# Group norm, 3x3 convolution and residual on one core: the variance, the root and the sum copies of a second half image put in another order

## The chip, the core and the metric

The kernel runs on one core of one Trainium2 chip, in one launch. Its time is device microseconds of that core; the times below are medians of repeated executions. PE is TensorE, DVE is VectorE, ACT is ScalarE, POOL is GpSimd and SP is SyncE. Each engine takes its instructions strictly in the order in which they are written for it, and a semaphore wait holds everything behind it on that engine.

## What is computed

For x of shape (32, 256, 64, 64) and a weight of shape (256, 256, 3, 3), all f32:

```python
def _gn(v, G=32, eps=1e-5):
    g = v.reshape(B_, G, C_ // G, H_, W_)
    m = jnp.mean(g, axis=(2, 3, 4), keepdims=True)
    s = jnp.var(g, axis=(2, 3, 4), keepdims=True)
    return ((g - m) / jnp.sqrt(s + eps)).reshape(v.shape)

x = x + conv3x3(_gn(x), weight)      # 64x64 output, zero padding of one pixel
```

The reference makes the convolution by a transform; the kernel makes it on PE.

## The kernel before

**Tiling.** An image has 256 channels (two blocks of 128 partitions, `c` = 0, 1) and is worked on in two halves of 32 rows (`h`). One half of one image is a unit, `u = 2*i + h`, 64 in all; a unit with h = 0 is called a first half here, one with h = 1 a second half. Vertically a fast algorithm with six points turns four output rows into six products. The points are handled as four items: pair A and pair B (two points each), and the two end points, called point 0 (`E0`) and point 5 (`E5`). DVE makes each item in f32 in `item` (two buffers in turn). ACT then writes its fp16 coarse half to `v_hi` (`high`, L305) and minus it to `v_lo` (`minus_high`, L301), and POOL sends a DMA that adds the f32 item to `v_lo` (L253), which leaves the fine half. PE needs both halves, and makes three products of each item: coarse by coarse, fine by coarse and coarse by fine weights.

**PE per unit, in this order.** Pair A, then pair B (L515): for each point b = 0, 1 and each output block c = 0, 1 a group of 18 matmuls into one PSUM bank. Between b = 0 and b = 1 ACT must have copied the bank out (`copy_first`, L311, to `extra`). Then `inner` and `outer` (L530), the products of the end points; between them ACT copies banks out (`keep_inner`, L326 and L327, to `first`), `outer` waits for that. Where pair A or B is done, ACT copies the bank as the pair's sum (`copy_sum`, L317, to `sumdiff`).

**DVE per unit.** `rows_end(u, 1)` makes point 5's rows (L721 to L732); in a second half `variance` (L598 to L621) and `make_gain` (L628 to L639) for the next image; `gather_pair(A)` (L740) and `add_a` (L751) bring pair A's results into `xbuf`; `rows_a` and `rows_b` (L660 to L667, L707 to L714) make the next unit's pairs; in a first half `centre` makes minus the mean; `rows_end(u + 1, 0)` makes the next unit's point 0; `gather_pair(B)`, `add_b` (L757, L758) and `gather_ends` (L766 to L773) finish the unit, and SP stores it (L190) and loads the image after next into its place (L184). A row set is written into the item buffer only when ACT has taken the coarse half of the item two before and that item's fine half has landed (`set_free`).

**Statistics of the next image.** They are made beside the unit's own work. ACT sums the four pieces in the first half (`add_up`, L262), DVE makes the mean, ACT sums squares of block 0 at the end of the first half and of block 1 at the start of the second (`square_up`, L268), DVE makes the variance, ACT the root (`root_up`, L274), DVE the gain and the shift, and ACT writes the normalised rows of the next image's first half to `xn` (`norm_edges`, L281; `norm_rows`, L284 and L288) in the second half. The last image has no such work.

**What sets the order.** It is written out by hand, in `unit` of each engine's program. The waits that matter below: `root_up` waits for the variance; the variance for both sums of squares; `copy_first(u, B, c)` for PE's first point of pair B and for `gather_pair(A)`, since both use `extra`; `copy_sum(u, A, c)` for the pair's product; `norm_rows` for the gain; `minus_high` for DVE's rows.

Of the kernel before, what the change touches and what calls it, by code (L numbers as in the profile page):

```python
# [5 lines left out]
def groupnorm_conv3x3_residual(nc: bass.Bass, x: bass.AP, weight: bass.AP, out: bass.AP):  # L6
# [27 lines left out]
    A, B, E0, E5 = range(4)  # L34
# [7 lines left out]
    with ExitStack() as ctx:  # L42
# [214 lines left out]
        def _(act):  # L257
# [72 lines left out]
            def unit(i, par, h, last=False):  # L330
# [4 lines left out]
                if h == 1 and stats:  # L335
                    square_up(i + 1, 1 - par, 1)
                    copy_first(u, A, 1)
                    root_up(i + 1)
                minus_high(u, E0)
                high(u, E0)  # L340
                if not (h == 1 and stats):
                    copy_first(u, A, 1)
                if h == 0 and stats:
                    add_up(i + 1, 1 - par, 0, 0)
                copy_sum(u, A, 0)
                if h == 1 and stats:
                    norm_edges(i + 1, 0)
                    norm_rows(i + 1, 1 - par, 0, 0)
                else:
                    minus_high(u, E5)  # L350
                    high(u, E5)
                copy_sum(u, A, 1)
                if h == 0 and stats:
                    add_up(i + 1, 1 - par, 0, 1)
                if h == 1 and stats:
                    norm_rows(i + 1, 1 - par, 0, 1)
                copy_first(u, B, 0)
                if h == 0 and stats:
                    add_up(i + 1, 1 - par, 1, 0)
                if h == 1 and stats:  # L360
                    minus_high(u, E5)
                    high(u, E5)
                copy_first(u, B, 1)
                if h == 0 and stats:
                    add_up(i + 1, 1 - par, 1, 1)
                if ahead:
# [228 lines left out]
        def _(dve):  # L595
# [199 lines left out]
            def unit(i, par, h, last=False):  # L795
                u = 2 * i + h
                stats = not last
                ahead = not (last and h == 1)
                if isinstance(u, int) and u == 0:
                    rows_end(u, 0)  # L800
                rows_end(u, 1)
                if h == 1 and stats:
                    variance(i + 1)
                    make_gain(i + 1)
                gather_pair(u, A)
                add_a(u, par, h)
                if ahead:
                    rows_a(u + 1)
                    rows_b(u + 1)
                if h == 0 and stats:  # L810
                    centre(i + 1)
                if ahead:
                    rows_end(u + 1, 0)
                gather_pair(u, B)
                add_b(u, par, h)
                if ahead:
                    gather_ends(u, par, h)
                else:
                    gather_last(u, par, h)
# [103 lines left out]
```

## Time and profile before

| | us |
|---|---|
| median of 3 runs | 2822.15 |
| lowest, highest | 2820.71, 2823.18 |
| the profiled execution | 2821.66 |
| its span | 2819.7 |
| PE busy in the span | 2697.6 (96%) |
| DVE busy | 2365.3 (84%) |
| ACT busy | 2196.5 (78%) |

The difference of 2 us between the profiled execution and its span lies ahead of the first and behind the last recorded instruction. A view of a timeline gives the start of an instruction, its duration, and in brackets the idle time of its engine right ahead of it with what ended that. On ACT and DVE successive rows overlap by about 0.1 us, and a matmul's row outlasts its slot in the array by 0.16 us; starts are therefore compared with starts. A busy engine is not the bound in itself: one reads what the engine with the least room waits for, and then what that releaser was doing.

### The profile page before, as it was taken

The page shows a single profiled execution, that of the slowest core. Times are in us where ns is not written, and L with a number is a line of the kernel's source. Part 1 is how long each engine was busy: PE and PEld are TensorE (multiplying, and loading weights), DVE is VectorE, ACT ScalarE, POOL GpSimd, SP SyncE. Part 2 cuts the span into 40 slices and gives each one's busy share as a digit, 9 for nine tenths or more (in the row PEclk, how much of TensorE's full clock was granted, in tenths as well). Part 3 has the DMA queues.
Part 4 walks back from the last instruction along what each step waited for, and adds up shares of the span by engine and source line. Part 5 has one row for each costly group of instructions (what it writes and reads, how often), then busy time and mean ns, then how long its engine had stood idle before and what let it go on. Part 6 is the DMA issues. An engine that isn't in the chain of part 4 may idle for free.

```text
span 2819.7 us, 39325 instructions
## 1 busy us (share of the span) xinstructions
PE 2697.6 (96%) x15396; PEld 1502.6 (53%) x15396; DVE 2365.3 (84%) x2355; ACT 2196.5 (78%) x2003; POOL 225.6 (8%) x272
## 2 busy tenths in 40 slices
PE   4899999999999999999999999999999999999998
PEld 2455455555555555555555555555555555555555
DVE  8788888898888888888988888888889888889887
ACT  7778787778877787877787877878777878788773
POOL 1000000000000000000000000000000000000000
PEclk7999999999999999999999999999999999999999
DMA  5665656666656656666666566566666665665653
GB/s 153 140 164 113 169 132 145 163 138 145 157 119 164 167 113 167 136 142 163 141 140 161 118 165 167 112 164 140 141 163 143 135 163 117 165 165 116 162 114 92
DMA packets 75054, 406.95 MB, mean 144 GB/s; under 512 B 8304, under 2 KB 8816, under 8 KB 41968
## 3 DMA queue, kind: packets, MB, share of 16 engines
q0 software_dynamic: 37840, 135.55, 36.1%
q1 hardware_dynamic: 37152, 270.81, 26.0%
q14 instruction: 51, 0.42, 0.0%
q8 instruction: 11, 0.18, 0.0%
HBM read 136.58 MB, written 134.22 MB: 96 GB/s over the span
## 4 chain that ended last, share of the span: by engine, by line
DVE 32%; DMA 19%; issue 12%; ACT 7%; PE 3%; DVEq 0%; SPq 0%; ACTq 0%
DMA xbuf<-in_x_dram 8%; DMA out_dram<-xbuf 6%; DMA v_lo<-item 5%; DVE first L766 4%; DVE xbuf L758 4%; DVE diff L707 3%; DVE sumdiff L740 3%; PE prod L515 2%; DVE xbuf L773 2%; DVE item L660 2%; DVE diff L721 2%; DVE item L730 2%; ACT xn L284 2%; ACT v_hi L305 2%; ACT v_lo L301 2%
## 5 line engine op out<-in xcount | busy, mean ns | idle before, releaser
L515 PE MATMUL prod<-v_hi,u_hi 128*128 128x504 f16 (+1 forms) x3072 | 1170.7, 381 | 93.7 <-ACT extra L311 61.3
L515 PE MATMUL prod<-v_lo,u_hi 128*128 128x504 f16 (+1 forms) x3072 | 1170.1, 381 | 0.0
L515 PE MATMUL prod<-v_hi,u_lo 128*128 128x504 f16 (+1 forms) x3072 | 1169.6, 381 | 0.0
L301 ACT ACTIVATE v_lo<-item 128x2048 f16<-128x2048 f32 x255 | 486.3, 1907 | 156.0 <-DVE item L667 114.3
L530 PE MATMUL prod<-v_hi,ue_hi 128*128 128x256 f16 x2048 | 558.8, 273 | 9.5 <-ACT first L327 9.1
L530 PE MATMUL prod<-v_hi,ue_lo 128*128 128x256 f16 x2048 | 558.2, 273 | 0.0
L530 PE MATMUL prod<-v_lo,ue_hi 128*128 128x256 f16 x2048 | 558.2, 273 | 0.0
L515 PEld LDWEIGHTS prod<-v_hi,u_hi 128*128 128x128 f16 x3072 | 301.3, 98 | 476.1 <-ACT extra L311 94.8
L515 PEld LDWEIGHTS prod<-v_hi,u_lo 128*128 128x128 f16 x3072 | 301.6, 98 | 365.6 <-issue 4.4
L515 PEld LDWEIGHTS prod<-v_lo,u_hi 128*128 128x128 f16 x3072 | 301.5, 98 | 350.6 <-issue 3.3
L305 ACT ACTIVATE v_hi<-item 128x2048 f16<-128x2048 f32 x255 | 485.4, 1904 | 0.0
L740 DVE SCALAR_TENSOR_TENSOR sumdiff<-sumdiff,extra 128x1024 f32<-128x1024 f32 x128 | 156.5, 1223 | 342.3 <-ACT sumdiff L317 201.0
L253 POOL DMA_DIRECT2D v_lo<-item x252 | 215.9, 857 | 2491.3 <-ACT v_lo L301 2437.5
L262 ACT ACTIVATE xbuf<-xbuf 128x2048 f32<-128x2048 f32 x128 | 244.1, 1907 | 158.6 <-DMA xbuf<-in_x_dram 158.3
L751 DVE TENSOR_TENSOR xbuf<-xbuf,sumdiff 128x4096 f32<-128x4096 f32 x64 | 283.2, 4425 | 2.2
L707 DVE TENSOR_TENSOR diff<-xn 128x4096 f32<-128x4096 f32 x64 | 282.8, 4418 | 0.0
L284 ACT ACTIVATE xn<-xbuf,shift,gain 128x2048 f32<-128x2048 f32 x128 | 263.6, 2082 | 0.0
L268 ACT ACTIVATE xn<-xbuf,negmean 128x4096 f32<-128x4096 f32 x64 | 237.3, 3708 | 1.7 <-DVE negmean L613 1.7
L530 PEld LDWEIGHTS prod<-v_hi,ue_hi 128*128 128x128 f16 x2048 | 200.3, 98 | 52.9 <-ACT first L327 22.6
L530 PEld LDWEIGHTS prod<-v_lo,ue_hi 128*128 128x128 f16 x2048 | 200.4, 98 | 29.3
L530 PEld LDWEIGHTS prod<-v_hi,ue_lo 128*128 128x128 f16 x2048 | 200.4, 98 | 23.3
L317 ACT ACTIVATE sumdiff<-prod,unsc 128x512 f32<-128x512 f32 x256 | 172.4, 673 | 45.2 <-PE prod L515 45.2
(105 smaller groups left out, 2236.7 us busy)
## 6 DMA issues: line engine op xcount, KB each, us to landing
xbuf<-in_x_dram SPq DMA_DIRECT2D x128, 1024.0 KB, 6.9
out_dram<-xbuf SPq DMA_DIRECT2D x128, 1024.0 KB, 4.2
v_lo<-item POOLq DMA_DIRECT2D x255, 512.0 KB, 5.8
xbuf<-in_L_conv_weight_dram SPq DMA_DIRECT2D x1, 1152.0 KB, 5.3
item<-in_L_conv_weight_dram SPq DMA_DIRECT2D x1, 1152.0 KB, 7.6
ue_lo<-xbuf POOLq DMA_DIRECT2D x2, 256.0 KB, 4.1
u_lo<-v_lo POOLq DMA_DIRECT2D x1, 384.0 KB, 5.0
u_lo<-sumdiff POOLq DMA_DIRECT2D x1, 384.0 KB, 7.3
```

The costliest lines, as they stand in the source:

```text
L253: pool.dma_start(v_lo[:, item_kind(n), :], item[:, n % 2, :], accum_op=ALU.add).then_inc(lo_added[item_kind(n)], 16)
L262: nc.scalar.activation(xbuf[:, par, h, c, :], xbuf[:, par, h, c, :], ACT.Copy, accum_out=sums[:, CH * h + c:CH * h + c + 1]).then_inc(sums ...
L268: nc.scalar.activation(xn[:, :, 1:HALF + 1, :].rearrange("p c r w -> p c (r w)"), xbuf[:, par, :, c, :], ACT.Square, bias=negmean[:, c:c + 1],
L284: ins = nc.scalar.activation(xn[:, c, 1:HALF + 1, :].rearrange("p r w -> p (r w)"), xbuf[:, par, h, c, :], ACT.Identity, bias=shift[:, c:c ...
L301: nc.scalar.activation(v_lo[:, k, :], item[:, k % 2, :], ACT.Copy, scale=-1.0).then_inc(nhi_ready, 1)
L305: nc.scalar.activation(v_hi[:, k, :], item[:, k % 2, :], ACT.Copy).then_inc(hi_ready, 1)
L317: nc.scalar.activation(sumdiff[:, c, :, 0, :], prod[:, PAIR_BANKS[k][c], :].rearrange("p (t w) -> p t w", w=W), ACT.Copy, scale=unsc[:, FR ...
L515: ins = nc.tensor.matmul(bank[:, :, o0:o1], w[:, 2 * k + b, col:col + P], v[:, ci, :, b, o0 + kw - 1:o1 + kw - 1], start=(b == 0 and n == ...
L530: ins = nc.tensor.matmul(bank, w[:, l, q, col:col + P], v[:, q, ci, :], start=(opens and n == 0), stop=(closes and n == 3 * CH - 1), skip_ ...
L707: nc.vector.tensor_tensor(flat[:, :, :, 1:W + 1], xn[:, :, 2:HALF + 2, :], xn[:, :, 0:HALF, :], ALU.subtract).then_inc(diff_ready, 1)
L740: nc.vector.scalar_tensor_tensor(difference, total_of, -1.0 if k == A else -2.0, doubled, ALU.mult, ALU.add).then_inc(pair_read, 1)
L751: nc.vector.tensor_tensor(xr, xr, both.unsqueeze(2).broadcast_to([P, CT, 2, 2 * W]), ALU.add).then_inc(rows_added, 1)
```

## The change

In a second half (not of the last image) and there alone:

- DVE makes the variance ahead of point 5's rows and not behind them. `make_gain` stays behind them.
- ACT takes the root behind point 0's minus and coarse half and not ahead of them.
- ACT makes point 5's minus and then pair A's second sum copy ahead of the normalised rows; before, the first block of normalised rows stood ahead of that copy, and point 5's minus and coarse half behind `copy_first(B, 0)`.
- The second block of normalised rows goes behind `copy_first(B, 0)`, and point 5's coarse half behind `copy_first(B, 1)`.

```diff
                 if h == 1 and stats:
                     square_up(i + 1, 1 - par, 1)
                     copy_first(u, A, 1)
-                    root_up(i + 1)
                 minus_high(u, E0)
                 high(u, E0)
-                if not (h == 1 and stats):
+                if h == 1 and stats:
+                    root_up(i + 1)
+                else:
                     copy_first(u, A, 1)
...
                 copy_sum(u, A, 0)
-                if h == 1 and stats:
-                    norm_edges(i + 1, 0)
-                    norm_rows(i + 1, 1 - par, 0, 0)
-                else:
-                    minus_high(u, E5)
+                minus_high(u, E5)
+                if not (h == 1 and stats):
                     high(u, E5)
                 copy_sum(u, A, 1)
...
                 if h == 1 and stats:
-                    norm_rows(i + 1, 1 - par, 0, 1)
+                    norm_edges(i + 1, 0)
+                    norm_rows(i + 1, 1 - par, 0, 0)
                 copy_first(u, B, 0)
...
                 if h == 1 and stats:
-                    minus_high(u, E5)
+                    norm_rows(i + 1, 1 - par, 0, 1)
+                copy_first(u, B, 1)
+                if h == 1 and stats:
                     high(u, E5)
-                copy_first(u, B, 1)
...
+                if h == 1 and stats:
+                    variance(i + 1)
                 rows_end(u, 1)
                 if h == 1 and stats:
-                    variance(i + 1)
                     make_gain(i + 1)
```

ACT in a second half before, from pair A's second copy of a first point (L311) to pair B's second one; L301 is a minus, L305 a coarse half, L317 a sum copy, L284 and L288 normalised rows:

```order
115 L311 ACTIVATE extra<-prod,unsc 128x512
116 L274 ACTIVATE gn<-gn 128x2
117 L301 ACTIVATE v_lo<-item 128x2048
118 L305 ACTIVATE v_hi<-item 128x2048
119 L317 ACTIVATE sumdiff<-prod,unsc 128x8x64
120 L281 ACTIVATE xn<-zrow 128x2x64
121 L284 ACTIVATE xn<-xbuf,shift,gain 128x2048
...
123 L317 ACTIVATE sumdiff<-prod,unsc 128x8x64
124 L284 ACTIVATE xn<-xbuf,shift,gain 128x2048
...
126 L311 ACTIVATE extra<-prod,unsc 128x512
127 L301 ACTIVATE v_lo<-item 128x2048
128 L305 ACTIVATE v_hi<-item 128x2048
```

The same place on ACT in the changed kernel, again from pair A's second L311:

```order
115 L311 ACTIVATE extra<-prod,unsc 128x512
116 L301 ACTIVATE v_lo<-item 128x2048
117 L305 ACTIVATE v_hi<-item 128x2048
118 L274 ACTIVATE gn<-gn 128x2
119 L317 ACTIVATE sumdiff<-prod,unsc 128x8x64
120 L301 ACTIVATE v_lo<-item 128x2048
121 L317 ACTIVATE sumdiff<-prod,unsc 128x8x64
122 L281 ACTIVATE xn<-zrow 128x2x64
123 L284 ACTIVATE xn<-xbuf,shift,gain 128x2048
...
125 L311 ACTIVATE extra<-prod,unsc 128x512
126 L284 ACTIVATE xn<-xbuf,shift,gain 128x2048
...
128 L311 ACTIVATE extra<-prod,unsc 128x512
```

The root has moved behind two long instructions, both sum copies and point 5's minus (L301) stand ahead of all normalised rows, the second block of these stands between pair B's two L311, and point 5's coarse half comes behind both.

DVE at the start of a second half before, from the last add of the unit ahead (L773) through point 5's rows (L721 to L732) and the variance (`squares` to `gn`) to the first instruction of the gain (L628):

```order
163 L773 TENSOR_TENSOR xbuf<-xbuf,first 128x2x8x32
164 L721 SCALAR_TENSOR_TENSOR diff<-diff 128x16x66
165 L729 TENSOR_TENSOR item<-diff 128x512
...
168 L732 TENSOR_TENSOR item<-diff 128x512
169 L598 STREAM_TRANSPOSE turned<-squares 128x32
...
173 L621 TENSOR_SCALAR gn<-total 128x2
174 L628 RECIPROCAL gn<-gn 128x2
```

The same place on DVE in the changed kernel:

```order
163 L773 TENSOR_TENSOR xbuf<-xbuf,first 128x2x8x32
164 L598 STREAM_TRANSPOSE turned<-squares 128x32
...
168 L621 TENSOR_SCALAR gn<-total 128x2
169 L721 SCALAR_TENSOR_TENSOR diff<-diff 128x16x66
170 L729 TENSOR_TENSOR item<-diff 128x512
...
173 L732 TENSOR_TENSOR item<-diff 128x512
174 L628 RECIPROCAL gn<-gn 128x2
```

The five instructions of the variance have changed places with the five of point 5's rows; the gain stays where it was.

## Rows read from the trace of the kernel before

**Rows 1.** The page, part 1: busy us, share of the span, instructions.
```profile
PE 2697.6 (96%) x15396; PEld 1502.6 (53%) x15396; DVE 2365.3 (84%) x2355; ACT 2196.5 (78%) x2003; POOL 225.6 (8%) x272
```

**Rows 2.** Waits on PE, 149 to 2770 us: us in total, times, longest us.
```profile
PE prod L515 <- ACT extra L311: 51.2, 30, 2.4
PE prod L530 <- ACT first L327: 9.1, 32, 1.2
```

**Rows 3.** Windows: length, busy us (count) by engine, granted clock, DMA share, GB/s.
```profile
751.76:793.36 41.60, 41.60 (x242) 23.50 (x241) 36.44 (x34) 33.69 (x32) 2.57 (x3) 1.00 0.64 149
707.62:751.76 44.14, 42.09 (x242) 23.23 (x240) 36.22 (x40) 34.16 (x33) 4.28 (x5) 1.00 0.63 145
93.50:149.40 55.90, 45.81 (x240) 24.25 (x241) 43.38 (x51) 42.13 (x39) 4.28 (x5) 0.91 0.51 115
149.40:2770.80 2621.40, 2557.40 (x14642) 1423.97 (x14641) 2220.09 (x2189) 2066.10 (x1884) 209.06 (x244) 1.00 0.63 145
```

**Rows 4.** Timeline of PE: start us, us, instruction [idle before <-releaser].
```profile
732.81 0.39 PE L515 MATMUL prod<-v_hi,u_hi 128*128 128x512 f16 x1 [1.68 <-ACT extra L311]
...
746.54 0.28 PE L530 MATMUL prod<-v_hi,ue_hi 128*128 128x256 f16 x1 [0.26 <-ACT first L327]
...
905.31 0.61 PE L515 MATMUL prod<-v_hi,u_hi 128*128 128x512 f16 x1 [2.45 <-ACT extra L311]
...
907.85 0.62 PE L515 MATMUL prod<-v_hi,u_hi 128*128 128x504 f16 x1
```

**Rows 5.** Timeline of ACT in the second half that begins at 707.62 us.
```profile
715.99 0.67 ACT L311 ACTIVATE extra<-prod,unsc 128x512 f32<-128x512 f32 x1
722.39 0.20 ACT L274 ACTIVATE gn<-gn 128x2 f32<-128x2 f32 x1 [5.73 <-DVE gn L621]
722.50 1.89 ACT L301 ACTIVATE v_lo<-item 128x2048 f16<-128x2048 f32 x1
...
726.87 2.08 ACT L284 ACTIVATE xn<-xbuf,shift,gain 128x2048 f32<-128x2048 f32 x1
...
732.08 0.68 ACT L311 ACTIVATE extra<-prod,unsc 128x512 f32<-128x512 f32 x1
...
740.46 1.91 ACT L301 ACTIVATE v_lo<-item 128x2048 f16<-128x2048 f32 x1 [3.54 <-DVE item L667]
```

**Rows 6.** Timeline of DVE in the same unit.
```profile
717.47 1.25 DVE L721 SCALAR_TENSOR_TENSOR diff<-diff 128x1056 f32<-128x1056 f32 x1
...
721.27 0.20 DVE L598 STREAM_TRANSPOSE turned<-squares 128x32 f32<-128x32 f32 x1
...
729.96 1.22 DVE L740 SCALAR_TENSOR_TENSOR sumdiff<-sumdiff,extra 128x1024 f32<-128x1024 f32 x1 [6.18 <-ACT sumdiff L317]
...
735.56 2.35 DVE L660 SCALAR_TENSOR_TENSOR item<-xn 128x1024 f32<-128x1024 f32 x2
...
740.35 4.42 DVE L707 TENSOR_TENSOR diff<-xn 128x4096 f32<-128x4096 f32 x1
```

**Rows 7.** Timeline of DVE, ACT in the next first half, from 751.79 us.
```profile
761.73 0.68 DVE L773 TENSOR_TENSOR xbuf<-xbuf,first 128x512 f32<-128x512 f32 x1
...
770.63 1.22 DVE L740 SCALAR_TENSOR_TENSOR sumdiff<-sumdiff,extra 128x1024 f32<-128x1024 f32 x1 [4.42 <-issue]
...
780.08 1.91 ACT L262 ACTIVATE xbuf<-xbuf 128x2048 f32<-128x2048 f32 x1 [3.64 <-DMA xbuf<-in_x_dram]
```

**Rows 8.** Timelines in the first second half, from 93.57 us: DVE, ACT, PE.
```profile
113.62 1.25 DVE L721 SCALAR_TENSOR_TENSOR diff<-diff 128x1056 f32<-128x1056 f32 x1
...
128.22 0.67 ACT L311 ACTIVATE extra<-prod,unsc 128x512 f32<-128x512 f32 x1
...
128.95 0.61 PE L515 MATMUL prod<-v_hi,u_hi 128*128 128x512 f16 x1 [5.54 <-ACT extra L311]
```

**Rows 9.** The fine parts' transfers (L253): whole run; that issued at 768.45 us.
```profile
DMA to landing us min/median/max: 5.7/5.8/13.2
...
DMA to landing us min/median/max: 11.3/11.3/11.3
```


## The prediction

> **What bounds the kernel now.** Start with the page's first part [rows 1]: PE is busy 96% of the span and no other engine over 84%, so the question is what PE's remaining few per cent wait for. The list of waits on PE names one releaser above all [rows 2]: L311 on ACT, `copy_first`, 51.2 us in 30 waits from 149 us on, then L327, `keep_inner`, 9.1 us in 32. The windows cut one image into its two units [rows 3]: a unit of a first half lasts 41.60 us with PE busy throughout, and the second half before it 44.14 us at the same granted clock of 1.00, so the surplus is waiting. I take 41.60 us as the floor of a unit. From 149.40 to 2770.80 us there are 61 units (31 first halves, 30 second halves): 2621.4 us against 61 x 41.60 = 2537.6, a surplus of 83.8 us. Placing it by the starts of the matmuls, 78.6 us lie in the 30 second halves and 5.1 in the first ones. The timeline of PE shows the pattern of a second half [rows 4]: 1.68 us before pair B's second pass for `copy_first(B, 0)`, then 0.27 start to start for `copy_first(B, 1)`, then 0.26 us (0.42 start to start) at the outer terms for `keep_inner`. (By starts a wait is 0.16 us longer than the idle time shown, as a matmul's row outlasts its slot.)
>
> Why is that copy late? I count from the unit's first matmul, at 707.62 us, as +0; a pass of one output half takes 18 x 0.216 = 3.9 us. ACT has the second copy of pair A done by +9 [rows 5], then does nothing until the root at +14.8, since DVE delivers the variance only then [rows 6]: DVE finishes the unit before at +9.85, computes point 5's rows until +13.65, and then the variance, which takes to +14.7. Behind the root stand, on ACT's one queue, point 0's halves, the first sum copy, the normalised rows, and only at +24.5 `copy_first(B, 0)`. PE wanted it at +23.34. 5.7 us of ACT's idle time stand right ahead of 2.5 us of PE stall.
>
> **The change, part by part.** No instruction is added or removed; PE's, POOL's and SP's orders stay.
>
> 1. *Variance ahead of point 5's rows (DVE).* The five variance instructions take 1.0 us, from 721.27 us to the root. They start at +9.85 instead of +13.65 in the first such unit, and point 5's rows end 1.0 us later, +14.65. The new wait: the variance needs ACT's second sum of squares, which ended at +8.4 [rows 5]. Once DVE runs ahead (part 4) that wait binds at about +8.5; behind it stand point 5's rows, then ACT's minus of them, all with room as shown next.
>
> 2. *Root behind point 0's halves (ACT).* These need nothing of the variance. They run from +9.0 at 1.89 us each, overlapping by 0.1 [rows 5], to +12.6. The root finds the variance there (+9.5 to +10.8). ACT's 5.7 us of idling go, and the POOL transfer of point 0's fine part goes out 6 us earlier.
>
> 3. *Second sum copy and point 5's minus ahead of the normalised rows, point 5's high half behind the last copy (ACT).* Sum copy at +12.7; minus of point 5 when its rows are there, +13.3 to +14.7, done by +15.1 to +16.5; second sum copy +15.8 at the earliest, as pair A's last product is done at 4 x 3.89 + 0.2; edges and first normalised row block (0.2 us, then 2.1 us [rows 5] and a short boundary row), done by +18.9 to +19.6. `copy_first(B, 0)` can then start with its product at +19.65 and PE needs it at +23.34: 3 us to spare in place of 1.85 us late. (It also waits until `gather_pair(A)` has read `extra`; by part 4 that is at +17.7.) The second row block ends at +22.7, `copy_first(B, 1)` runs at +23.5 (wanted at +27.2), point 5's high half ends at +26 (wanted at +31.1). Both L311 stalls go: 1.85 + 0.27 us.
>
> 4. *Who else gains.* DVE's `gather_pair(A)` waited until 729.96 us, +22.3 [rows 6], for the second sum copy; now it has it at +16.4. The next unit's rows (`rows_a`) come up at +22.1 instead of +27.9, the second of them held to +23 by the second normalised block; they end at +26.9, where ACT waited 3.5 us for them until +32.8 [rows 5]. ACT's minus, sum copy, high and second sum copy (1.8 + 0.57 + 1.8 + 0.57) then end at +31.9, held by pair B's last product, and `keep_inner` starts with its product at +33.9; PE wants it at +36.4. So the 0.42 us go too. PE's next unit begins at +41.6. In the first half, ACT's last sum waited 3.64 us for an x load [rows 7], and with late loads `keep_inner` came late there (the 5.1 us). The load follows the store, which follows DVE's last add of the image before; relative to the unit's start that add moves from +10.6 (761.73 + 0.68 us, the unit from 751.79) to about +7, so the load comes 3 us earlier. DVE still waits there for pair A's sums (4.42 us, rows 7), so DVE does not become the bound: its busy time is 36.4 and 36.2 us in units of 41.6.
>
> 5. *The first second half*, from 93.57 us, is its own case. DVE began point 5's rows at 113.62 us, `copy_first(B, 0)` came at 128.22, and PE waited 5.54 us [rows 8] and then ran some eleven matmuls at half clock (0.61 us long and more in place of 0.38, about 2 us lost; the granted clock of the whole stretch is 0.91, rows 3). With the same steps point 5's rows end at 118.4 us, the normalised block at 123.4, and the copy releases PE at 124.1: 4.9 us less of waiting, and 2 us of half clock gone with the long wait. An earlier wait of 4.6 us in this unit is untouched. Its gain: 6.8 us.
>
> The sum: 78.6 + about 4 of the 5.1 + 6.8 = 89.4 us. The profiled execution took 2821.66 us (span 2819.7), giving 2732.3; the median shown is 0.5 us above it, so **2733 us**. Were every surplus and 8 us of the first second half to go, it would be 2730; there is no way below that but the spread of runs.
>
> One rule of the Trainium skill is weighed here. What the rows show: of the 30 waits of 1.3 to 2.5 us ahead of pair B's second pass, only the longest, 2.45 us, is followed by matmuls at half clock (seven, 905.31 to 907.85 us, 1.5 us lost [rows 4]), and the granted clock over 149.40 to 2770.80 is 1.00 [rows 3]. The page "TensorE: Matmul & The Clock Gate", section "A second HAM failure mode: psum-queue depth-cycling", says that short idles between groups of matmuls which rotate through PSUM banks make the clock go back and forth. If each of the 30 waits cost such 1.5 us of slow clock beside itself, the change would give 44 us more, 2689 us; the trace disagrees, and since no unit can go below 41.60 us I give that time no chance and keep the sum.
>
> **Rivals.**
>
> *A new wait on the fine part.* Point 0's fine part of a second half was issued at +17 (724.76 us), toward the end of the image's stores and loads. Now it goes out at +11, in the middle of them, and `rows_a` of the next unit may not overwrite its buffer before it lands. Such a transfer lands after 5.8 us as a rule, after 11.3 us when it meets the loads, 13.2 at the longest [rows 9]. I take 11.3 to 12, +23: DVE waits 1 us at +22. From that wait to the start of `keep_inner` lie 4.8 us of rows and 4.8 us of ACT, and it must start by +35.1, so the wait may last to +25.5. A landing within 14.6 us costs nothing; each us beyond costs 31. At 15.4 us, 25 us come back: 2758.
>
> *The change does not reach the copy.* From the end of point 5's rows to `copy_first(B, 0)` done lie a minus, a sum copy, edges and a block, and the copy: 1.8 + 0.57 + 2.5 + 0.73 = 5.6 us. So if DVE ended these rows after +17.7, 3 us later than in part 3 (the squares or the unit before slip), the copy would be late again. At 1.06 us late in each unit, half of the two L311 waits (2.12 x 30 = 64 us) and half of part 5 come back, 35 us: 2768 us. Against it: DVE waited 6.18 us in this unit [rows 6], which absorbs such a slip.
>
> *Slower than before.* The same landing, longer: beyond 14.6 + 2.6 = 17.2 us each second half loses more at the outer terms than the 2.6 us that it gains. At 18 us: (18 - 17.2) x 30 = 24 us above before, 2846 us. It decides from 17.2 us, 4 us over the longest of 252 landings; against it also that stores and loads are no more bytes than before.
>
> **How the numbers follow.** Forecast (PE without stalls, 2729 to 2737) 0.82; new wait on the fine part (2740 to 2790) 0.09; copy not reached (2755 to 2790) 0.04; slower 0.03; unforeseen within 0.2% 0.02. The first alone holds 0.82, but if one stall of the 0.4 us sort stays in every second half, 12 us come back, so the range goes from 2727 to 2752. A measurement of this kernel can tell about 0.2% (5.6 us) from no change: faster 0.95, same 0.02, slower 0.03.
>
> **What would show it.** In the profile after: second halves of 41.6 us; no L311 row on PE from 149 us on, and the L327 row gone or under 1 us; the root on ACT without idle time before it; minus of point 5 with a short wait for DVE's L732; DVE waiting about 1 us for ACT's L268 ahead of the variance, and 2 to 3 us ahead of L740. Wrong would be a PE wait on L327 of over 1 us in each unit together with a DVE wait on the v_lo DMA at L660 (the fine part), or L311 still there.

## The result, and the profile after

| | before | after |
|---|---|---|
| median, us | 2822.15 | 2734.12 |
| lowest, highest | 2820.71, 2823.18 | 2733.81, 2736.29 |
| span of the profiled execution | 2819.7 | 2732.3 |

The changed kernel takes 0.9691 of the time before (95% interval 0.9669 to 0.9713), 88.0 us less. The forecast was 2733 us.

The page after, part 1 (busy us, share of the span, instructions) and the first line of part 4 (the chain that ended last, shares by engine), answers to [rows 1]:

```profile
PE 2676.5 (98%) x15396; PEld 1509.5 (55%) x15396; DVE 2364.7 (87%) x2355; ACT 2209.7 (81%) x2003; POOL 225.6 (8%) x272
...
PE 91%; DVE 4%; DMA 3%; ACT 2%; issue 1%; DVEq 0%; ACTq 0%; SPq 0%
```

DVE's and ACT's busy times are what they were (ACT 13 us more, of 2200): no work went, only waiting. PE now carries 91% of the chain by itself. Before, the same two lines of the page had PE at 3%, and three kinds of transfer in the chain:

```profile
DVE 32%; DMA 19%; issue 12%; ACT 7%; PE 3%; DVEq 0%; SPq 0%; ACTq 0%
DMA xbuf<-in_x_dram 8%; DMA out_dram<-xbuf 6%; DMA v_lo<-item 5%; DVE first L766 4%; DVE xbuf L758 4%; DVE diff L707 3%; DVE sumdiff L740 3%; PE prod L515 2%; DVE xbuf L773 2%; DVE item L660 2%; DVE diff L721 2%; DVE item L730 2%; ACT xn L284 2%; ACT v_hi L305 2%; ACT v_lo L301 2%
```

(The chain could be followed back to 765 us only, so these shares sum to 73%.)

The waits on PE from 149 to 2700 us (total, times, longest) stand against [rows 2]:

```profile
PE prod L530 <- ACT first L327: 1.3, 1, 1.3
PE prod L515 <- ACT extra L311: 0.2, 1, 0.2
```

60.3 us in 62 waits became 1.5 us in two, and both lie in one unit, the first half of the second image. The windows after (length, busy us by engine, granted clock, DMA share, GB/s) show a first half, the second half ahead of it, the first second half, and the unit behind that, as [rows 3] did for all but the last:

```profile
727.60:769.20 41.60, 41.60 (x242) 23.48 (x241) 34.72 (x33) 33.93 (x33) 2.57 (x3) 1.00 0.66 150
685.99:727.60 41.61, 41.61 (x242) 23.50 (x241) 37.46 (x40) 34.39 (x31) 4.28 (x5) 1.00 0.67 153
93.50:143.13 49.63, 44.34 (x241) 23.60 (x240) 41.33 (x49) 42.60 (x40) 4.28 (x5) 0.93 0.58 131
143.13:186.58 43.45, 41.95 (x242) 23.32 (x241) 36.35 (x35) 33.95 (x32) 2.57 (x3) 1.00 0.63 144
```

By the starts of the matmuls all 30 later second halves last 41.60 us, and the surpluses over 41.60 compare so:

| surplus, us | forecast gain | before | after | gain |
|---|---|---|---|---|
| 30 second halves (units 3 to 61) | 78.6 | 78.6 | 0.0 | 78.6 |
| 30 first halves (units 4 to 62) | about 4, with unit 2 | 4.85 | 0.63 | 4.2 |
| units 0 to 2 (the start) | 6.8 | 23.15 | 18.9 | 4.2 |

The sum is 87.0 us, against 87.4 us by the spans; the rest lies ahead of unit 0. The miss is in the last row.

A second half after, ACT's timeline; the unit's first matmul starts at 686.03 us (+0), as it did at 707.62 in [rows 5]:

```profile
696.77 1.90 ACT L305 ACTIVATE v_hi<-item 128x2048 f16<-128x2048 f32 x1
698.57 0.19 ACT L274 ACTIVATE gn<-gn 128x2 f32<-128x2 f32 x1
698.66 0.68 ACT L317 ACTIVATE sumdiff<-prod,unsc 128x512 f32<-128x512 f32 x1
700.00 1.91 ACT L301 ACTIVATE v_lo<-item 128x2048 f16<-128x2048 f32 x1 [0.66 <-DVE item L732]
701.82 0.67 ACT L317 ACTIVATE sumdiff<-prod,unsc 128x512 f32<-128x512 f32 x1
...
705.68 0.69 ACT L311 ACTIVATE extra<-prod,unsc 128x512 f32<-128x512 f32 x1 [0.68 <-PE prod L515]
```

The root (L274) stands between two long instructions with no idle time in brackets. `copy_first(B, 0)` starts at +19.65, held by its own product on PE and by nothing else; the forecast said +19.65. DVE in the same unit, against [rows 6]:

```profile
694.48 0.69 DVE L773 TENSOR_TENSOR xbuf<-xbuf,first 128x512 f32<-128x512 f32 x1
695.08 0.20 DVE L598 STREAM_TRANSPOSE turned<-squares 128x32 f32<-128x32 f32 x1
...
702.58 1.23 DVE L740 SCALAR_TENSOR_TENSOR sumdiff<-sumdiff,extra 128x1024 f32<-128x1024 f32 x1 [1.55 <-ACT sumdiff L317]
...
709.39 2.36 DVE L660 SCALAR_TENSOR_TENSOR item<-xn 128x1024 f32<-128x1024 f32 x2 [1.12 <-DMA v_lo<-item]
```

and POOL, which had sent the fine part of point 0 that L660 waited for:

```profile
697.24 0.86 POOL L253 DMA_DIRECT2D v_lo<-item  x1 [8.35 <-ACT v_lo L301]
```

`gather_pair(A)` runs at +16.55 in place of +22.3. The fine part was issued at +11.2 and let DVE go on at +23.4, 12.15 us later: the 1.1 us wait of the rival, at its size. The variance has no wait of its own ahead of it; DVE came to it at +9.05, after the squares, not ahead of them.

### The profile page after: what moved, and what is told of

The parts are those of the page before. It is cut to its first block, busy times and chain, and to the rows that moved or that the text cites. A ratio compares the mean times of both kernels' runs of the same rounds, so it can differ in the third digit from the quotient of the medians.

```text
span 2732.3 us, 39325 instructions
## 1 busy us (share of the span) xinstructions
PE 2676.5 (98%) x15396; PEld 1509.5 (55%) x15396; DVE 2364.7 (87%) x2355; ACT 2209.7 (81%) x2003; POOL 225.6 (8%) x272
## 4 chain that ended last, share of the span: by engine, by line
PE 91%; DVE 4%; DMA 3%; ACT 2%; issue 1%; DVEq 0%; ACTq 0%; SPq 0%
PE prod L515 68%; PE prod L530 23%; DMA v_lo<-item 1%; DMA xbuf<-in_x_dram 1%; DMA out_dram<-xbuf 1%; DVE xbuf L758 0%; ACT v_lo L301 0%; DVE first L766 0%; ACT xbuf L262 0%; DVE sumdiff L740 0%; DMA xbuf<-in_L_conv_weight_dram 0%; DVE item L660 0%; DVE diff L707 0%; ACT v_hi L305 0%; PE prod L575 0%
## 5 line engine op out<-in xcount | busy, mean ns | idle before, releaser
L301 ACT ACTIVATE v_lo<-item 128x2048 f16<-128x2048 f32 x255 | 485.6, 1904 | 102.0 <-DVE item L667 74.7
L305 ACT ACTIVATE v_hi<-item 128x2048 f16<-128x2048 f32 x255 | 484.7, 1901 | 0.0
L253 POOL DMA_DIRECT2D v_lo<-item x252 | 215.8, 857 | 2403.5 <-ACT v_lo L301 2343.3
L262 ACT ACTIVATE xbuf<-xbuf 128x2048 f32<-128x2048 f32 x128 | 244.3, 1909 | 133.3 <-DMA xbuf<-in_x_dram 133.0
L311 ACT ACTIVATE extra<-prod,unsc 128x512 f32<-128x512 f32 x256 | 173.9, 679 | 114.3 <-PE prod L515 113.6
L284 ACT ACTIVATE xn<-xbuf,shift,gain 128x2048 f32<-128x2048 f32 x128 | 263.5, 2082 | 0.0
L530 PEld LDWEIGHTS prod<-v_lo,ue_hi 128*128 128x128 f16 x2048 | 200.2, 98 | 30.2
L530 PEld LDWEIGHTS prod<-v_hi,ue_lo 128*128 128x128 f16 x2048 | 200.1, 98 | 23.4
## 6 DMA issues: line engine op xcount, KB each, us to landing
xbuf<-in_x_dram SPq DMA_DIRECT2D x128, 1024.0 KB, 10.5
```

Of the source, the lines that this page charges most:

```text
L253: pool.dma_start(v_lo[:, item_kind(n), :], item[:, n % 2, :], accum_op=ALU.add).then_inc(lo_added[item_kind(n)], 16)
L262: nc.scalar.activation(xbuf[:, par, h, c, :], xbuf[:, par, h, c, :], ACT.Copy, accum_out=sums[:, CH * h + c:CH * h + c + 1]).then_inc(sums ...
L284: ins = nc.scalar.activation(xn[:, c, 1:HALF + 1, :].rearrange("p r w -> p (r w)"), xbuf[:, par, h, c, :], ACT.Identity, bias=shift[:, c:c ...
L301: nc.scalar.activation(v_lo[:, k, :], item[:, k % 2, :], ACT.Copy, scale=-1.0).then_inc(nhi_ready, 1)
L305: nc.scalar.activation(v_hi[:, k, :], item[:, k % 2, :], ACT.Copy).then_inc(hi_ready, 1)
L311: nc.scalar.activation(extra[:, c, :], prod[:, PAIR_BANKS[k][c], :], ACT.Copy, scale=unsc[:, TWICE_A if k == A else FOUR_B, c:c + 1]).then ...
```

## The experiments

Times are medians. A ratio is to the kernel before, timed with the same chip; a gain in us is against 2822.15 us. Times with a + are from the first matmul of their unit, as medians over the units of the middle of the run. Extra lines in an edit shift the line numbers of the rows by one to three.

### One part at a time

**The variance alone**, on the kernel before:

```diff
-                rows_end(u, 1)
                 if h == 1 and stats:
                     variance(i + 1)
+                rows_end(u, 1)
+                if h == 1 and stats:
                     make_gain(i + 1)
```

> The kernel before with one edit: the variance ahead of point 5's rows on DVE; ACT as before. Theory (loop): before, the time of a second half is set by a loop of DVE and ACT (unit finished on DVE, variance, root, ACT's queue up to the second sum copy, gather_pair(A), next rows), which is 2.6 us longer per image than PE's own work; any single cut of it by more than 2.6 us gives the whole gain. Here the root comes at about +10.8 instead of +14.8 (+ counts from the unit's first matmul), copy_first(B, 0) starts at about +20.5 instead of +24.5 and is wanted at +23.3: about 2737 us. The fine part of point 0 goes out at +13 into the loads, lands at about +25, which leaves keep_inner 0.6 us, so up to 2750 us. Rival (additive): each part brings its own share of the 88 us, and the shares of this run, of e3 and of e4 sum to 88; about 2790 us here.

2739.38 us (2738.61 to 2743.89), ratio 0.971 (0.9693 to 0.9726). This one step gives 83 of the 88 us. PE's waits from 149 us on, all of them:

```profile
PE prod L530 <- ACT first L327: 2.3, 3, 1.3
```

ACT still idles 57.1 us ahead of the root, 1.8 us in each second half, and it costs nothing: `copy_first(B, 0)` is at +21.17, and PE wants it at +23.34.

**ACT's parts without the variance** (the changed kernel with DVE's order of before, the diff above turned round):

> The changed kernel with the variance back behind point 5's rows on DVE: ACT's edits alone. Loop theory: root at +14.8 with 2 us of idle ACT ahead of it, second sum copy at about +17.8 instead of +21.6, copy_first(B, 0) at +20.3, wanted at +23.3: the whole gain but for about 1 us in the first second half, 2735 to 2738 us. Additive rival: the 88 us less what e1 brings.

2735.75 us (2734.97 to 2735.87), ratio 0.969 (0.9674 to 0.9707). So ACT's parts alone give the gain as well, and the two halves of the change, 83 and 86 us, don't add up.

**The root alone**, on the kernel before:

```diff
                     copy_first(u, A, 1)
-                    root_up(i + 1)
                 minus_high(u, E0)
                 high(u, E0)
-                if not (h == 1 and stats):
+                if h == 1 and stats:
+                    root_up(i + 1)
+                else:
                     copy_first(u, A, 1)
```

> The kernel before with one edit: the root behind point 0's minus and high half on ACT. Loop theory: root still at +14.8, but 3.6 us of work moved ahead of it; second sum copy at +18.5, copy_first(B, 0) at +20.8, copy_first(B, 1) at +25, none late: 2735 to 2740 us. Additive rival: a third of the gain, about 2790 us.

2760.80 us (2757.77 to 2763.73), ratio 0.978 (0.9764 to 0.9797). The expectation missed by 20 us. PE's waits from 149 us on are now another kind:

```profile
PE prod L531 <- ACT first L327: 20.9, 25, 1.1
PE prod L516 <- ACT extra L311: 0.3, 1, 0.3
```

All but 1.3 us of the surplus is in first halves (25.6 us): the copy is in time, and `keep_inner` of the first half is late behind ACT's fourth sum, which waits for a load. That sum starts at +29.38 there, against +27.51 in the changed kernel.

```profile
762.57 1.91 ACT L262 ACTIVATE xbuf<-xbuf 128x2048 f32<-128x2048 f32 x1 [3.65 <-DMA xbuf<-in_x_dram]
```

The load follows DVE's last add of the image before. In this kernel the add ends at +9.91, since DVE's second half is still the late one (variance at +13.65, `gather_pair(A)` at +19.56), and the sum starts 19.5 us behind it. This chain was followed in the trace and not tried by itself; in the kernel before the add was as late (+10.11), and the sum still started at +28.50, 18.4 us behind it.

**The order of the copies alone** (the changed kernel with variance and root where they stood before):

> The kernel before with one edit: point 5's minus and the second sum copy ahead of the normalised rows, the second block behind copy_first(B, 0), point 5's high half last (root and variance as before). Loop theory: the stretch from the root to the second sum copy falls by only 0.95 us (a minus of 1.8 us stands in it instead of edges and a block of 2.5 and with the 0.2 rest), so the loop is shortened by 0.95 us an image: 31 x 0.95 = 29 us, 2790 us, with PE waiting about 1.3 us for copy_first(B, 0), nothing for (B, 1), and 0.3 for keep_inner. Rival (only the copy's place in the queue matters): copy_first(B, 0) moves from +24.5 to +23.9 and the 0.27 us wait goes, keep_inner unchanged: 0.8 us, 2797 us. Additive rival: 2760 us.

2799.51 us (2798.63 to 2800.28), ratio 0.9917 (0.9901 to 0.9934). PE's waits:

```profile
PE prod L514 <- ACT extra L311: 34.6, 30, 1.6
PE prod L529 <- ACT first L327: 11.7, 32, 1.2
```

`gather_pair(A)` came 0.72 us sooner (+22.34 to +21.62), and the kernel gained 23 us in 30 images, 0.77 us each. The time lies nearer to the 2797 us of the rival (only the copy's place in the queue) than to the 2790 us of the loop theory, and the sizes alone don't tell the two apart. `keep_inner` does: PE still waits for it, so it sets the end of the unit, and it starts at +36.89 in place of +37.60, sooner by as much as `gather_pair(A)`, and 1.6 us behind the product that it copies. So here the copy order pays about what it takes out of the way from the root to DVE's gather; the loop theory had that at 0.95 us, and it was 0.72.

**Variance and root, the copies as before** (the diffs of the first and the third run together):

> The kernel before with two of the three parts: variance ahead of point 5's rows, root behind point 0's halves; the sum copy, the normalised rows and point 5's halves stay where they were. Loop theory: the second sum copy comes at about +16.9 (root +12.6, a sum copy, edges and a block), as good as in the changed kernel, so the third part is not needed: 2734 to 2738 us. Rival: the third part brings what is left between e1 or e3 and the whole, so without it a few us of PE waits on L311 or L327 stay in each unit, 2745 us or more.

2738.02 us (2737.02 to 2738.87), ratio 0.9704 (0.9689 to 0.9719). The third part brings at most some 4 us on top of these two.

**What follows.** Taken alone, variance, root and copies gain 83, 61 and 23 us, 167 together, and the whole change gains 88. That is what a loop does. Before, it ran once an image. In the second half it went through DVE's last adds, point 5's rows, the variance, the root, ACT's queue up to pair A's second sum copy, DVE's gather, its rows and its last adds. In the first half the chain of the trace goes on by transfers, in 22 of the some 24 images over which it can be followed: the store (7.7 us of the chain on average), the load into its place (10.3 us), ACT's fourth sum, pair A's minus and its fine part (5.8 us), for which DVE waits ahead of point 0's rows (L729), and from there to the last adds of that half. DVE's own work reaches L729 some 0.7 us sooner (24.3 us in 34 waits), so two ways of nearly the same length lie side by side there. The loop was 2.8 us longer (83.5 us of surplus in 30 images) than PE's 83.2 us (2 x 41.60). A single cut of that size brings it under PE's time, and what is cut beyond it is spare. By the start of `gather_pair(A)` the variance takes out 3.3 us (+22.34 to +19.04), the root 2.8 (to +19.56), the copies 0.7: the first is enough by itself, the third isn't, and the second is just enough in second halves, where nearly no surplus is left. For second halves alone the lateness of the copies in one unit, 2.5 us, would say the same; it doesn't say that surplus comes up in first halves. What the root alone leaves there, 25.6 us, goes by the load, which the next runs look at.

### How much room the new order has

**Point 0's fine part later.** On the changed kernel, POOL sends it only after pair A's first sum copy, at +13.85 in place of +11.2:

```diff
                 pool.wait_ge(nhi_ready, n)
+                if n % 8 == 6:
+                    pool.wait_ge(sum_copied, n - 1)
```

> The changed kernel; POOL sends the fine part of point 0 in second halves only after pair A's first sum copy, +13.4 instead of +11.1. Nothing else moves. It lands after 12.1 us in the changed kernel (median), so now at about +25.5. Theory of the prediction (only keep_inner of the second half limits, a landing may take 14.6 us from +11): no cost or a few tenths of a us per image, 2734 to 2740 us. Rival (the load loop of the first halves is nearly critical): DVE's next rows, and with them its last adds of the image, the store, the load and ACT's last sum in the next first half come 2 us later; that sum stood at +28.3 in the changed kernel, and in e3 first halves lost 1 us with the sum a few tenths later. So 1.5 to 2 us in each of 31 first halves, 2780 to 2796 us.

2741.33 us (2740.67 to 2742.67), ratio 0.9712 (0.9695 to 0.9728), 7 us above the changed kernel. The waits on this transfer and on PE:

```profile
DVE item L662 <- DMA v_lo<-item: 45.7, 29, 2.7
PE prod L532 <- ACT first L329: 2.8, 6, 1.3
```

The transfer now takes 10.5 us at the median in place of 12.1 and lands at +24.4, within the limit of the forecast (14.6 us from +11); DVE's rows start at +24.47 in place of +23.38. Second halves lose 0.9 us over all 30, next to nothing, as the forecast said of such a landing. But first halves now hold 5.2 us of surplus in place of 0.6, and the first three units 1.7 us more: the delay passes down DVE to its last add (+8.15 to +9.23), and from there to the load (fourth sum at +28.61). The landing had room where the forecast looked, and little where it didn't.

**The last adds 1.2 us later.** On the changed kernel, one DVE instruction that does nothing useful, ahead of `gather_ends` in second halves:

```diff
                 add_b(u, par, h)
+                if h == 1 and not last:
+                    dve.wait_ge(fours_added, u + 1)
+                    spare = sumdiff[:, :, :, 1, :].rearrange("p c t w -> p (c t) w")
+                    nc.vector.tensor_tensor(spare, spare, spare, ALU.add).then_inc(paused, 1)
+                    dve.wait_ge(paused, i + 1)
                 if ahead:
                     gather_ends(u, par, h)
```

> The changed kernel with an idle instruction of 1.2 us on DVE in second halves, between add_b and gather_ends (it works on a part of sumdiff that nobody reads any more). Theory of the prediction (the load has 3 us of room, DVE waits 4.4 us in the first half): no change, 2734 us. Rival (load loop nearly critical): store and load 1.3 us later, ACT's last sum at +29.5, keep_inner 1.0 to 1.3 us late in 31 first halves, 2765 to 2775 us, with the PE wait on L327 back.

2738.52 us (2737.77 to 2741.88), ratio 0.9705 (0.9688 to 0.9721): 4 us for 37 us of added DVE work. The fourth sum moves from +27.51 to +28.48, and first halves gather 5.6 us of surplus. A first half begins to lose when that sum starts after about +28.5; the room is 1 us at the median. Neither side of the expectation was right: there is a cost, but not the 30 to 40 us of the rival.

**The same, with less traffic.** The fine parts of points 0 and 5 in first halves are cut to 64 of 2048 columns, beside the added instruction. This kernel leaves out the rest of these fine parts, so its result is not that of the computation; only its time is used.

```diff
+                part = 64 if n % 8 in (2, 3) else CT * 2 * W
-                pool.dma_start(v_lo[:, item_kind(n), :], item[:, n % 2, :],
+                pool.dma_start(v_lo[:, item_kind(n), 0:part], item[:, n % 2, 0:part],
```

> e6, and POOL's fine parts of point 0 and point 5 in first halves are cut to 64 of 2048 columns (the rest of these fine parts is left out of the computation). If the load is late because these transfers share the DMA engines with store and load, the load comes several us earlier and the cost of e6 is gone: 2733 to 2736 us. Rival (the load's lateness is its own, 17 to 20 us of store and load whatever else runs): as e6.

2734.00 us (2733.09 to 2735.68), ratio 0.9686 (0.967 to 0.9702): the 4 us are gone. ACT's waits for the loads, first with the full transfers, then with the cut ones:

```profile
ACT xbuf L263 <- DMA xbuf<-in_x_dram: 156.8, 62, 3.8
```

```profile
ACT xbuf L264 <- DMA xbuf<-in_x_dram: 1.2, 3, 0.5
```

The last load lands at +20.3 in place of +28.5, though DVE's last add ends later than with the full transfers (+9.6 against +9.1). The queue of SP shows how; each row is two issues, and its duration runs to the end of the second. A first half with the full transfers, stores, then loads:

```profile
2485.60 2.88 SPq L191 DMA_DIRECT2D out_dram<-xbuf  x2
2489.67 7.70 SPq L185 DMA_DIRECT2D xbuf<-in_x_dram  x2
```

and with the cut ones:

```profile
2481.71 2.88 SPq L191 DMA_DIRECT2D out_dram<-xbuf  x2
2485.79 3.38 SPq L185 DMA_DIRECT2D xbuf<-in_x_dram  x2
```

The second load goes into the place that the second store leaves, so it waits for that store to land. From the first store's issue to the second load's it takes 11.8 us with the fine parts beside them and 7.5 us without. So the load is late because of POOL's transfers beside it and its stores, not because DVE's last add is late. This agrees with the Trainium skill, page "DMA: Bandwidth & Descriptors", section "Queues, rings and completion order", which says that each DMA engine takes turns, packet by packet, between the queues that have work for it. No run here shows the turns themselves.

**The last adds 3.8 us later** (the edit above with three such instructions in a row):

> The changed kernel with three idle instructions on DVE ahead of gather_ends in second halves, 3.8 us in place of e6's 1.25. In the changed kernel the last add ends at +8.15 of the first half (median), the load lands 19.3 us later at +27.5 and the first half loses time once it lands after +28.5. Theory (load loop with 1.0 us of room, then one for one): 3.8 - 1.0 = 2.8 us in each of 31 first halves, 2734 + 85 = 2819 us. Rival (most of the delay is taken up by waits of DVE and the DMA engines, as e6 lost only 4 of 39 us): 2750 to 2770 us.

2774.21 us (2773.93 to 2776.42), ratio 0.9835 (0.982 to 0.985): 40 us above the changed kernel, 1.3 us an image for 3.8 us of work. It is nearer to the rival. But the wait that grew isn't the one that either theory named. ACT hardly waits for loads any more (133.0 us in 62 waits in the changed kernel); what it waits for is DVE:

```profile
ACT v_lo L302 <- DVE item L733: 213.6, 63, 5.8
ACT v_lo L302 <- DVE item L668: 193.8, 62, 7.3
...
ACT xbuf L263 <- DMA xbuf<-in_x_dram: 13.8, 17, 2.8
```

The last add ends at +12.81, 4.7 us later than in the changed kernel, and yet the fourth sum starts at +25.97, 1.5 us earlier. `keep_inner` starts at +36.30, 1.2 us after the point from which PE loses, by this chain through both engines in a first half (DVE, then ACT, then DVE, then ACT):

```profile
2439.16 0.69 DVE L774 TENSOR_TENSOR xbuf<-xbuf,first 128x512 f32<-128x512 f32 x1
...
2442.96 0.69 DVE L733 TENSOR_TENSOR item<-diff 128x512 f32<-128x512 f32 x1
```

```profile
2443.68 1.91 ACT L302 ACTIVATE v_lo<-item 128x2048 f16<-128x2048 f32 x1 [4.28 <-DVE item L733]
...
2447.30 0.67 ACT L318 ACTIVATE sumdiff<-prod,unsc 128x512 f32<-128x512 f32 x1
```

```profile
2448.06 1.22 DVE L741 SCALAR_TENSOR_TENSOR sumdiff<-sumdiff,extra 128x1024 f32<-128x1024 f32 x1 [4.41 <-issue]
```

```profile
2458.57 1.91 ACT L302 ACTIVATE v_lo<-item 128x2048 f16<-128x2048 f32 x1 [3.78 <-DVE item L668]
...
2463.33 0.68 ACT L327 ACTIVATE first<-prod,unsc 128x512 f32<-128x512 f32 x1
```

So with DVE 3.8 us longer the load isn't the bound, and the loop of DVE and ACT is again, at 84.46 us an image.

**One more block on ACT.** On the changed kernel, a block of normalised rows (2.1 us) is written twice ahead of `copy_first(B, 0)`:

```diff
                     norm_edges(i + 1, 0)
+                    nc.scalar.activation(xn[:, 0, 1:HALF + 1, :].rearrange("p r w -> p (r w)"),
+                                         xbuf[:, 1 - par, 0, 0, :], ACT.Identity,
+                                         bias=shift[:, 0:1], scale=gain[:, 0:1]).then_inc(paused, 1)
+                    act.wait_ge(paused, i + 1)
                     norm_rows(i + 1, 1 - par, 0, 0)
```

> The changed kernel with one normalised block written twice on ACT ahead of copy_first(B, 0) in second halves, 2.1 us more. Prediction: that copy has 3 us to spare, no L311 wait, 2734 to 2736 us. Rival (the copy has only the 0.7 us of idle ACT ahead of it): 1.4 us x 31, 2777 us.

2735.93 us (2735.6 to 2737.19), ratio 0.9693 (0.9677 to 0.9709). The copy starts at +21.12, PE doesn't wait for it, and no second half is longer than 41.60 us. So at least 1.5 of the 3 us that the forecast gave the copy are there (+19.65 to +21.12); the rest wasn't tried.

### The start

The forecast's poorest term was the first second half. **The first image in another order** (ACT copies pair A's banks ahead of pair B's minus and coarse half, and `copy_first(B, 0)` ahead of the root; DVE gathers pair A sooner; later images as in the changed kernel), cut to its core:

```diff
+                copy_first(1, A, 0)
                 minus_high(1, B)
                 high(1, B)
+                copy_first(1, A, 1)
...
+            def unit_second():
+                square_up(1, 1, 1)
+                copy_sum(1, A, 0)
+                copy_sum(1, A, 1)
+                minus_high(1, E0)
+                copy_first(1, B, 0)
+                root_up(1)
+                minus_high(1, E5)
...
+                if h == 1 and early:
+                    variance(i + 1)
+                    gather_pair(u, A)
```

> The changed kernel with another order in the first image only: ACT takes copy_first(A, 0) of the first second half right behind the four sums and copy_first(A, 1) ahead of the squares; DVE makes point 0's rows, gather_pair(B) and add_b ahead of the mean; then in that second half both sum copies go ahead of point 0's minus, and the halves and normalised blocks are spread behind the copies that PE waits for. PE waited 4.9 us there for copy_first(A, 0), ran 1.9 us of half clock, and waited 1.9 us in the next first half. Theory: the waits go, but the next first half then loses some 2 to 4 us to the load, since DVE's last adds move only 4 us: 2 to 6 us less than the changed kernel, 2728 to 2732 us. Rival (the start is bound by the x loads, what is won comes back whole): 2734 us.

2734.30 us (2733.99 to 2735.14), ratio 0.9691 (0.9678 to 0.9704): nothing gained, as the rival had it. The first second half is 4.4 us shorter (45.21 against 49.64) and holds its clock at 1.00:

```profile
93.65:138.86 45.21, 42.18 (x244) 23.51 (x242) 37.78 (x44) 40.74 (x38) 3.42 (x4) 1.00 0.61 143
138.86:185.07 46.21, 43.54 (x238) 23.88 (x239) 40.11 (x39) 37.35 (x35) 3.42 (x4) 0.96 0.60 137
```

but the unit behind it is 2.8 us longer (46.21 against 43.45), and five later first halves add 2.6 us where the changed kernel has 0.6. ACT's row in that next unit, 3.45 us of waiting for the load, ahead of which it had already waited 1.66 us for the load before:

```profile
170.44 1.91 ACT L262 ACTIVATE xbuf<-xbuf 128x2048 f32<-128x2048 f32 x1 [3.45 <-DMA xbuf<-in_x_dram]
```

What is won ahead of the loads is waited for at the loads. That the loads alone pace the first images was not tried by itself.

## Why the prediction was right, and where it wasn't

**The bound and the floor: right.** PE's two waits were the surplus, but for 1.5 us of half clock behind one of them, and 41.60 us was the floor: no later second half is longer or shorter. Once the 30 waits were gone, units came to 41.60 us and not below, and the granted clock, 1.00 before, is 1.00 after. The rule weighed in the prediction (the Trainium skill, page "TensorE: Matmul & The Clock Gate", section "A second HAM failure mode: psum-queue depth-cycling") would have given 2689 us had each wait cost 1.5 us of clock beside itself; only the longest did, so there was no more than that to win back.

**The parts 1 to 3: right to 0.1 us where PE is concerned.** Root without idle at +12.54 (forecast +12.6), `gather_pair(A)` at +16.55 (+16.4), `copy_first(B, 0)` at +19.65 (+19.65), `keep_inner` at +33.94 (+33.9). Of the copy's 3 us of room 1.5 were used by the added block without cost. One forecast of part 1 did not come: DVE does not wait for the squares ahead of the variance. The forecast had DVE come to it ahead of about +8.5, where the squares end; it comes at about +9, since DVE waits in the first half for a fine part:

```profile
765.85 0.72 DVE L729 TENSOR_TENSOR item<-diff 128x512 f32<-128x512 f32 x1 [1.90 <-DMA v_lo<-item]
```

That wait is 38.7 us in 34 times over the run, where it was 24.3 us in 34 before. Ahead of `gather_pair(A)` DVE waits 1.55 us in the unit shown, where the forecast had 2 to 3.

**What the forecast didn't say: how little of the change was needed.** It worked out three parts in one chain and was right on the sum, since together they were more than enough: they bring `gather_pair(A)` 5.8 us forward where 2.8 us were missing. It never asked what one part would do. The variance by itself gives 83 us, though it ends point 5's rows later and shortens ACT's idling only from 5.7 to 1.8 us.

**Part 4, first halves: right size (4.2 us of the forecast 4) by luck, wrong reason.** The step that failed is "so the load comes 3 us earlier". The last add moved from +10.11 to +8.15, 2 us and not 3.6: DVE's rows start at +23.4, held by the fine part, where this part had them at +22.1 (the forecast gave the wait of 1 us in its rival and left it out here). And the fourth sum moved by 1.0 us only (+28.50 to +27.51). SP's queue after, in a first half that starts at 727.63 us:

```profile
733.91 2.91 SPq L190 DMA_DIRECT2D out_dram<-xbuf  x2
738.11 8.18 SPq L184 DMA_DIRECT2D xbuf<-in_x_dram  x2
```

```profile
755.91 1.92 ACT L262 ACTIVATE xbuf<-xbuf 128x2048 f32<-128x2048 f32 x1 [3.66 <-DMA xbuf<-in_x_dram]
```

The same queue before, in the first half that starts at 751.79 us:

```profile
760.06 2.91 SPq L190 DMA_DIRECT2D out_dram<-xbuf  x2
767.18 3.06 SPq L184 DMA_DIRECT2D xbuf<-in_x_dram  x2
```

The first store goes out at +6.3 in place of +8.3, but the second load's issue ends at +18.7 in place of +18.5, and in both units the load is waited for until +28.3: here nothing is left of the stores' 2 us. The run with less traffic shows the fine parts beside them as the cause. 1 us was just enough: the run with the last adds 1.2 us later has it all back. The forecast counted 3 us of room at this place, and had no rival there; two of the runs (the fine part later, the root alone) lost their time through it.

**Part 5, the first second half: mis-sized.** The unit itself gained 6.2 us (55.88 to 49.64) of the forecast 6.8: the wait on the copy fell from 5.7 to 0.37 us, 0.5 us came at the outer terms, 0.3 us came at the earlier wait, and of 3.9 us lost to half clock 1.7 came back: the 2.2 us behind the long wait went, as forecast, but behind the earlier wait eleven matmuls ran slow in place of eight (2.2 us against 1.7). But the next unit grew from 41.88 to 43.45 us, by waits of 1.3 and 0.2 us, which the forecast left at nothing, and the unit ahead was 0.45 us longer. So 4.2 us instead of 6.8. It is the same gap as in part 4: the forecast didn't ask when the load behind the first second half would land. The fourth sum there starts at +30.2, where before it was +28.7:

```profile
173.61 1.91 ACT L262 ACTIVATE xbuf<-xbuf 128x2048 f32<-128x2048 f32 x1 [2.66 <-DMA xbuf<-in_x_dram]
```

**The rivals.** The new wait on the fine part is real: its landing went from 7.5 us to 12.1 at the median (13.0 at the longest) when its issue moved from +17.1 to +11.1 into the burst, just above the forecast's 11.3 to 12. It costs PE nothing in second halves; it is what holds DVE's last adds 1.1 us back (part 4). Its free limit of 14.6 us was right for second halves and too wide for the whole kernel: a landing at +24.4 in place of +23.3 cost 7 us, most of it by the load. The copy not reached, and the slower case, didn't come near: no landing came to 17.2 us.

## What to carry to other kernels

Where several engines with queues in order feed each other round an image, measure the surplus of the loop per round first: cuts longer than it don't add, and one of them may be enough. When a step is moved forward, ask for every transfer behind it what else is on the DMA engines at its new time; a transfer that is issued 2 us earlier into a busy stretch may land no earlier at all. A delay instruction put at one place, at two sizes, shows in two runs how much room a place has and what binds behind it.

## What the runs showed of the hardware

- A transfer of 512 KB that adds to SBUF lands after 5.8 us as a rule, and after 12.1 us at the median when it is issued 11 us into a unit, beside 1 MB stores and loads. The bytes moved are the same in both kernels.
- Two such transfers beside a burst of two stores and two loads of 1 MB hold the last load up by 8 us (+28.5 against +20.3).
- Starting the stores later can make the loads land earlier: with the last add at +12.81 the fourth sum started at +25.97, with it at +8.15 at +27.51. In the first case POOL's transfer was issued 3.7 us ahead of the first store and the second load's issue ended 7.9 us after that store's; in the second case 0.7 us behind it, and 12.4 us. POOL's issue in the changed kernel, then POOL's and SP's in the one with the late adds:

```profile
734.63 0.86 POOL L253 DMA_DIRECT2D v_lo<-item  x1 [7.83 <-ACT v_lo L301]
```

```profile
2433.85 0.86 POOL L254 DMA_DIRECT2D v_lo<-item  x1 [7.83 <-ACT v_lo L302]
```

```profile
2437.50 2.91 SPq L191 DMA_DIRECT2D out_dram<-xbuf  x2
2442.36 3.00 SPq L185 DMA_DIRECT2D xbuf<-in_x_dram  x2
```

That it is this order that decides, rather than the time, was seen and not tried by itself.
